# Routing the first four tiles as one group, and W1's subtraction moved from GpSimd to VectorE

## The chip, the cores and the metric

The kernel runs on one core of a Trainium2 chip. Its metric is the device time of one execution in microseconds (us); the time given is the median of several executions. VectorE (DVE), ScalarE (ACT), GpSimd (POOL), TensorE (PE) and SyncE (SP, which issues most loads) run their own instruction queues and wait for one another by semaphores.

## What is computed

128 graphs of 128 nodes with 128 features pass a message-passing layer and then a mixture-of-experts layer, in float32:

```
x   = x + relu(LN(x) @ W_upd + (adj^T @ (LN(x) @ W_msg)) / deg + bias)     # per graph
xf  = LN(x)                                                               # 16384 tokens of 128
p   = softmax(xf @ gate_w + gate_b)                                       # 8 experts
top-2 experts a, b of each token, with weights p_a, p_b
out = x + sum over e in {a, b} of p_e * (gelu(xf @ W1[e] + b1[e]) @ W2[e] + b2[e])
```

LN is a layer norm with no gain or shift, deg the number of in-neighbours, and W1[e] is 128x256.

## The kernel before

**First stage.** A tile is 4 graphs, and there are 32. Tile k goes through: statistics of x (line 718, eight tiles ahead), normalisation on ScalarE (L591, three ahead), transposes and the projection by both weight matrices on TensorE (L1157, L1167, one ahead), copies of the result to SBUF on ScalarE (L604), aggregation over the adjacency on TensorE (L1182), and on VectorE the degrees (L779 to L785), the mean messages (`pre`, L792) and the new x (`pay_early` or `pay_late`, L800), each for tile k in loop step k. The new x is transposed (L1174) and multiplied by the gate's weights (L1191), and its own statistics are taken (L809). The order on each engine is written out by hand in loops over k from -9 to 32. The norm's few small operations (`norm`, seven on VectorE and two on ScalarE) run in a step k that ends a group of `NORM_GROUPS` or of `ROUTE_GROUPS`, on the columns of both.

**Routing.** When a group of `ROUTE_GROUPS` is complete, its tokens are routed: `route(j, i)` for i from 1 to 27, some 28 VectorE operations on tiles as wide as the group has graphs (top two of eight experts, the pair's number, a running count of the members of each of 28 pairs), with two exponentials on ScalarE (`take_powers`, `take_second_power`) and four small matmuls on TensorE (`place`). `route_share` spreads them over the loop steps of the next group's tiles by `SHARES`: a following group of four tiles takes steps 1 to 9, 10 to 18 and 19 to 27 in its first three tiles. `routes(...)` calls between the other work of a step take one routing step each, and `routes(ROUTE)` at the end of a loop step takes what is left of the share. Before the change the groups are 1, 1, 2, five of 4 and four of 2. So the group of tile 0 is routed in loop step 1, that of tile 1 in steps 2 and 3, that of tiles 2 and 3 in steps 4 to 6, that of tiles 4 to 7 in steps 8 to 10.

**Scatter.** A group's last routing step (L945) lets GpSimd scatter its rows to an internal DRAM tensor, sorted by pair of experts: one indirect DMA for each graph (L560), 128 in all.

**W1.** The second stage multiplies by W1 as a rounded part and a rest. The raw W1 (128 partitions x 2048) is loaded by SyncE (L421), ScalarE rounds it in loop step 3 (L664, semaphore `w1_hi_ready`), and the rest is a subtraction of 128x2048 (L548, `w1_lo_ready`), which before the change stands in GpSimd's queue ahead of the scatters of tile 2, behind those of tiles 0 and 1. SyncE stores both parts to DRAM (L435) after the x load of tile 18, which waits for tile 6's result; GpSimd in step 16 and VectorE in step 20 wait for that store, as `pay_late` shares its memory.

**Second stage.** After the last scatter (`scattered`), 91 tiles of 256 slots are loaded back (L463) and go through norm (L1094), transposes, two products and the sum of both experts' results (L1102 to L1127), and are scattered to the output (L572).

The constants `goes_on` hold one piece for each size of group in `SIZES`, and the semaphore counts of all engines follow from `ROUTE_GROUPS`.

Of the kernel before, what the change touches and what calls it, by code (L numbers as in the profile page):

```python
# [5 lines left out]
F32 = mybir.dt.float32  # L6
# [4 lines left out]
ALU = mybir.AluOpType  # L11
# [8 lines left out]
H = 256  # L20
# [17 lines left out]


NORM_GROUPS = [1, 1, 2] + 7 * [4]  # L40
ROUTE_GROUPS = [1, 1, 2] + 5 * [4] + 4 * [2]
SIZES = sorted(set(ROUTE_GROUPS))
MOST = 4 * G
STATS_AHEAD = 8
# [37 lines left out]
def firsts(groups):  # L82
    return [sum(groups[:i]) for i in range(len(groups))]


NORM_FIRST = firsts(NORM_GROUPS)
ROUTE_FIRST = firsts(ROUTE_GROUPS)


def group_of(first, k):  # L90
    return max(i for i, f in enumerate(first) if f <= k)
# [26 lines left out]

NORM_SLOTS = [k for k in range(BEGIN, TILES) if norm_ends(k) is not None or ends(ROUTE_GROUPS, k) is not None]


def norm_part(k):

    n1 = G * NORM_GROUPS[norm_ends(k)] if norm_ends(k) is not None else 0
    n2 = G * ROUTE_GROUPS[ends(ROUTE_GROUPS, k)] if ends(ROUTE_GROUPS, k) is not None else 0
    return slice(MOST - n1, MOST + n2)


def route_share(k):

    if k <= 0:
        return None
    j = group_of(ROUTE_FIRST, k - 1) if k < TILES else len(ROUTE_GROUPS) - 1
    if k < TILES and k > 0:
# [3 lines left out]
        j = own - 1  # L138
        n, i = ROUTE_GROUPS[own], k - ROUTE_FIRST[own]
    else:  # L140
# [19 lines left out]
def gnn_moe(nc, x, adj, w_msg, w_upd, gnn_bias, gate_w, gate_b, w1, b1, w2, b2, out, scratch, w1_dram):  # L160
# [5 lines left out]
    with ctx:  # L166
# [88 lines left out]
        w1_raw = sb("w1_raw", [P, E, H], of=stage)  # L255
        w1_block = sb("w1_block", [P, E, W1_ROW], F32R, of=stage)
# [64 lines left out]
        w1_in = sem("w1_in")  # L321
        w1_hi_ready = sem("w1_hi_ready")
        w1_lo_ready = sem("w1_lo_ready")
# [170 lines left out]
        @block.gpsimd  # L494
        def _(pool):
            nc.gpsimd.memset(mean_of[:], 1.0 / P)
            nc.gpsimd.memset(ident[:], 0.0).then_inc(blank, 1)
            nc.gpsimd.memset(h_rows[:, :, :, 2 * P:], 1.0)
            pool.wait_ge(blank, 1)
            nc.gpsimd.affine_select(out=ident[:], in_=ident[:], compare_op=ALU.not_equal, fill=1.0, base=0,  # L500
                                    pattern=[[-1, P]], channel_multiplier=1).then_inc(consts_ready, 1)

            nc.gpsimd.memset(not_before_16[:], -1.0).then_inc(blank, 1)
            nc.gpsimd.memset(goes_on[:], 1.0).then_inc(blank, 1)
            nc.gpsimd.memset(ones_16[:], 1.0)
            pool.wait_ge(blank, 3)
            nc.gpsimd.affine_select(out=not_before_16[:], in_=not_before_16[:], compare_op=ALU.is_ge, fill=0.0, base=0,
                                    pattern=[[-1, P]], channel_multiplier=1)
            for n in SIZES:
                nc.gpsimd.memset(goes_on_for(n).rearrange("p (c s) -> p c s", s=G * n + 1)[:, :, 0:1], 0.0)  # L510
            nc.gpsimd.iota(rank[:], [[0, MOST], [-1, E]], base=E, channel_multiplier=0,
                           allow_small_or_imprecise_dtypes=True)
            nc.gpsimd.iota(base_16[:, 0], [[TOKENS, NP]], base=0, channel_multiplier=0,
                           allow_small_or_imprecise_dtypes=True)
            nc.gpsimd.iota(base_16[:, 1], [[SLOTS, NP]], base=0, channel_multiplier=0,
                           allow_small_or_imprecise_dtypes=True)
            for a in range(E - 1):
                at = PAIRS.index((a, a + 1))
                nc.gpsimd.iota(pair_code[:, at:at + E - 1 - a], [[-1, E - 1 - a]], base=E * (E - a) + E - a - 1,
                               channel_multiplier=0, allow_small_or_imprecise_dtypes=True)  # L520
            nc.gpsimd.iota(pay_early[:, :, TOKEN].bitcast(I32), [[P, EARLY]], base=0, channel_multiplier=1)\
              .then_inc(consts_ready, 1)
            nc.gpsimd.memset(table[:, 0], 1.0)
            nc.gpsimd.memset(table[:, 2], 0.0).then_inc(blank, 1)
            nc.gpsimd.memset(table[:, 3], 1.0).then_inc(blank, 1)
            nc.gpsimd.memset(zeros[:], 0.0)

            nc.gpsimd.iota(base_row[:], [[REGION, NP]], base=0, channel_multiplier=0,
                           allow_small_or_imprecise_dtypes=True)
            nc.gpsimd.iota(tile_col[:], [[0, 1]], base=0, channel_multiplier=1, allow_small_or_imprecise_dtypes=True)  # L530
            nc.gpsimd.iota(slot_col[:], [[1, SUB]], base=0, channel_multiplier=SUB,
                           allow_small_or_imprecise_dtypes=True)

            pool.wait_ge(blank, 5)
            for a in range(E - 1):
                at = PAIRS.index((a, E - 1))
                if a < E - 2:
                    nc.gpsimd.memset(table[:, 2, at:at + 1], 1.0)
                last = nc.gpsimd.memset(table[:, 3, at:at + 1], float(a + 2 - (E - 1)) if a < E - 2 else 0.0)
            last.then_inc(plan_consts, 1)  # L540

            for j, n in enumerate(ROUTE_GROUPS):
                for k in range(ROUTE_FIRST[j], ROUTE_FIRST[j] + n):
                    if k == 2:

                        pool.wait_ge(w1_hi_ready, 1)
                        pool.wait_ge(w1_in, 3 * 16)
                        nc.gpsimd.tensor_tensor(w1_block[:, :, H:2 * H], w1_raw[:], w1_block[:, :, 0:H].bitcast(F32),  # L548
                                                ALU.subtract).then_inc(w1_lo_ready, 1)
                    if k == EARLY // G - 4:  # L550
                        pool.wait_ge(w1_stored, 16)
                        nc.gpsimd.iota(pay_late[:, :, TOKEN].bitcast(I32), [[P, GRAPHS - EARLY]], base=EARLY * P,
                                       channel_multiplier=1).then_inc(late_tokens, 1)
                    if k == 0:
                        pool.wait_ge(consts_ready, 2)
                    if k == EARLY // G:
                        pool.wait_ge(late_tokens, 1)
                    pool.wait_ge(route_step, ROUTE * (j + 1))
                    for g in range(G * k, G * k + G):
                        pool.indirect_dma_start(scratch, bass.IndirectOffsetOnAxis(rows_at[:, g:g + 1], 0), pay(g),  # L560
                                                None, bounds_check=NP * REGION - 1, oob_is_err=False)\
                            .then_inc(scattered, 16)

            pool.wait_ge(fill_ready, 1)
            pool.wait_ge(plan_consts, 1)
            _, fill_at = nc.values_load_multi_w_load_instructions(
                fill_row[0:1, ACT_FILLS:], engines=[mybir.EngineType.Pool], min_val=0, max_val=NP * REGION - SLOTS)

            for t in range(PTILES):
                pool.wait_ge(result_ready, t + 1)  # L570
                for s in range(SUB):
                    pool.indirect_dma_start(out_rows, bass.IndirectOffsetOnAxis(out_at[:, t % OUT_RING, s:s + 1], 0),  # L572
                                            result[:, t % OUT_RING, s], None, bounds_check=TOKENS - 1,
                                            oob_is_err=False).then_inc(out_stored[t % OUT_RING], 16)
                if ACT_FILLS + t < NP:
                    fill(pool, fill_at[t], ACT_FILLS + t)
# [123 lines left out]
        def _(dve):  # L700
            nc.vector.memset(by_pair(members, 0)[:, :, 0], 0.0).then_inc(running_clear, 1)

            def centre_weights():
                dve.wait_ge(mean_done, 1)
                nc.vector.tensor_tensor(w_c[:], w_all[:], ps_place[:, 0:2 * P + E], ALU.subtract).then_inc(w_c_ready, 1)

                dve.wait_ge(w_c_ready, 1)
                dve.wait_ge(bias_in, 16)
                nc.vector.scalar_tensor_tensor(w_c[:, 0:P], bias_rows[:], 1.0 / P, w_c[:, 0:P], ALU.mult, ALU.add)\  # L709
                  .then_inc(w_c_ready, 1)  # L710
# [237 lines left out]
            for k in range(BEGIN, TILES + 1):  # L948
# [3 lines left out]
                def routes(count):  # L952

                    nonlocal step
                    for _ in range(count):
                        if step < behind:
                            route(routed, step)
                            step += 1
# [44 lines left out]
                norm(k, 5)  # L1003
                if k == BEGIN + 2:
                    centre_weights()
                routes(ROUTE)


# [299 lines left out]
```

## Time and profile before

| | before |
|---|---|
| median of 3 runs | 588.44 us (587.18 to 589.05) |
| profiled execution | 586.07 us |
| its span, first to last instruction | 584.40 us |
| granted TensorE clock, mean | 0.938 |
| VectorE busy | 507.8 us (87%) |
| TensorE busy | 498.9 us (85%) |
| GpSimd busy | 333.3 us (57%) |
| ScalarE busy | 330.5 us (57%) |

The profile is that of one execution. Its own time lies 1.67 us above its span and 2.37 us below the median of the runs. Busy shares are means over the two stages, whose limits differ.

### The profile page before, as it was taken

The page shows a single profiled execution, that of the slowest core. Times are in us where ns is not written, and L with a number is a line of the kernel's source. Part 1 is how long each engine was busy: PE and PEld are TensorE (multiplying, and loading weights), DVE is VectorE, ACT ScalarE, POOL GpSimd, SP SyncE. Part 2 cuts the span into 40 slices and gives each one's busy share as a digit, 9 for nine tenths or more (in the row PEclk, how much of TensorE's full clock was granted, in tenths as well). Part 3 has the DMA queues.
Part 4 walks back from the last instruction along what each step waited for, and adds up shares of the span by engine and source line. Part 5 has one row for each costly group of instructions (what it writes and reads, how often), then busy time and mean ns, then how long its engine had stood idle before and what let it go on. Part 6 is the DMA issues. An engine that isn't in the chain of part 4 may idle for free.

```text
span 584.4 us, 15580 instructions
## 1 busy us (share of the span) xinstructions
PE 498.9 (85%) x3810; PEld 464.4 (79%) x3810; DVE 507.8 (87%) x2137; ACT 330.5 (57%) x800; POOL 333.3 (57%) x372
## 2 busy tenths in 40 slices
PE   3778888889888772059999999999999999999993
PEld 2657777677776562049999999999999999999993
DVE  5899999999999998149899989999989999989993
ACT  4947778787776621025555555555555555555551
POOL 3025225677777776706776555555555555555555
PEclk9987999999998965569999999999999999999997
DMA  8946664445211111659988678878878877777730
GB/s 223 244 143 199 195 169 139 121 143 151 70 49 52 53 52 52 185 145 271 279 257 237 199 209 252 224 220 237 242 225 241 239 223 213 223 207 235 211 85 0
DMA packets 92904, 103.99 MB, mean 178 GB/s; under 512 B 14036, under 2 KB 63726, under 8 KB 92817
## 3 DMA queue, kind: packets, MB, share of 16 engines
q1 hardware_dynamic: 80064, 82.24, 50.7%
q0 software_dynamic: 10592, 19.06, 9.5%
q10 hardware_dynamic: 2160, 1.70, 0.9%
q8 instruction: 34, 0.56, 0.4%
q14 instruction: 54, 0.43, 0.3%
HBM read 79.90 MB, written 26.56 MB: 182 GB/s over the span
## 4 chain that ended last, share of the span: by engine, by line
DVE 68%; issue 14%; DVEq 4%; PE 3%; DMA 2%; POOL 2%; SPq 2%; ACT 2%; POOLq 1%; ACTq 0%
DVE with_low L1102 8%; DVE xn L1094 8%; DVE plus_low L1122 7%; DVE with_both L1107 7%; DVE pre L792 6%; DVE xt_lo L1086 4%; DVE st L809 3%; DVE st L718 3%; DVE result L1127 2%; DVE pay_early L800 2%; DVEq L1107 2%; DVE pay_late L800 1%; DVE first L867 1%; POOL out L572 1%; DMA pay_c<-scratch 1%
## 5 line engine op out<-in xcount | busy, mean ns | idle before, releaser
L572 POOL DMA_INDIRECT out<-result,out_at x182 | 184.8, 1015 | 140.1 <-DVE result L1127 101.5
L1269 PE MATMUL ps_y<-w_all,gel 128*128 x1456 | 177.0, 275 | 0.0
L1269 PEld LDWEIGHTS ps_y<-w_all,gel 128*128 128x128 f32 x1456 | 170.1, 192 | 0.0
L686 ACT ACTIVATE gel<-ps_hid,w_s 128x256 f32<-128x256 f32 x364 | 142.7, 474 | 38.5 <-PE ps_hid L1260 38.1
L560 POOL DMA_INDIRECT scratch<-pay_early,rows_at x80 | 83.8, 1048 | 88.6 <-issue 49.6
L1258 PE MATMUL ps_hid<-xt_hi,w_s 128*128 128x256 f32 x364 | 111.9, 308 | 0.4 <-DVE xt_lo L1086 0.4
L679 ACT ACTIVATE xt_hi<-ps_xt 128x256 fp32r<-128x256 f32 x91 | 35.0, 384 | 129.1 <-PE ps_xt L1246 128.9
L1259 PE MATMUL ps_hid<-xt_lo,w_s 128*128 128x256 f32 x364 | 102.9, 283 | 0.0
L1260 PE MATMUL ps_hid<-xt_hi,w_s 128*128 128x256 f32 x364 | 102.8, 282 | 0.0
L1107 DVE SCALAR_TENSOR_TENSOR with_both<-b_rows,pay_c,with_low 128x128 f32<-128x128 f32 x182 | 56.3, 349 | 25.0 <-DVE with_low L1102 24.9
L1258 PEld LDWEIGHTS ps_hid<-xt_hi,w_s 128*128 128x128 f32 x364 | 69.1, 190 | 4.7 <-DVE xt_lo L1086 1.0
L1259 PEld LDWEIGHTS ps_hid<-xt_lo,w_s 128*128 128x128 f32 x364 | 69.3, 190 | 0.0
L1260 PEld LDWEIGHTS ps_hid<-xt_hi,w_s 128*128 128x128 f32 x364 | 69.1, 190 | 0.0
L1094 DVE TENSOR_SCALAR xn<-pay_c 128x128 f32<-128x128 f32 x182 | 54.1, 339 | 16.3 <-DMA pay_c<-scratch 16.3
L1167 PE MATMUL ps_h<-w_c,xt 128*128 128x256 f32 x256 | 66.8, 408 | 1.1 <-DVE w_c L709 1.1
L1127 DVE SCALAR_TENSOR_TENSOR result<-ps_y,pay_c,plus_low 128x128 f32<-128x128 f32 x182 | 55.5, 347 | 3.2
L560 POOL DMA_INDIRECT scratch<-pay_late,rows_at x48 | 47.2, 984 | 17.5 <-issue 16.0
L1167 PEld LDWEIGHTS ps_h<-w_c,xt 128*128 128x128 f32 x256 | 50.3, 207 | 7.9 <-ACT xt L598 1.5
L1102 DVE SCALAR_TENSOR_TENSOR with_low<-b_rows,pay_c 128x128 f32<-128x128 f32 x182 | 56.0, 347 | 0.3 <-issue 0.3
L1122 DVE SCALAR_TENSOR_TENSOR plus_low<-ps_y,pay_c,with_both 128x128 f32<-128x128 f32 x182 | 54.9, 343 | 0.3 <-PE ps_y L1269 0.3
L591 ACT ACTIVATE xn<-xs,shift,rstd 128x128 f32<-128x128 f32 x128 | 52.4, 483 | 1.2 <-DVE shift L770 1.2
L1246 PE MATMUL ps_xt<-ident,xn 128*128 128x128 f32 x182 | 35.4, 278 | 18.9 <-DVE xn L1094 18.9
(159 smaller groups left out, 712.4 us busy)
## 6 DMA issues: line engine op xcount, KB each, us to landing
w_s<-w_dram SPq DMA_DIRECT2D x182, 257.0 KB
pay_c<-scratch SPq DMA_DIRECT2D x91, 133.0 KB
xs<-in_x SPq DMA_DIRECT2D x32, 256.0 KB, 3.8
adjs<-in_adj SPq DMA_DIRECT2D x32, 256.0 KB, 4.3
out<-result,out_at POOLq DMA_INDIRECT x182
w_dram<-w_block SPq DMA_DIRECT2D x1, 2056.0 KB, 11.1
scratch<-zeros POOLq DMA_DIRECT2D x14, 133.0 KB, 3.6
scratch<-zeros ACTq DMA_DIRECT2D x11, 133.0 KB, 4.0
```

The lines of the kernel that those rows point to most:

```text
L560: pool.indirect_dma_start(scratch, bass.IndirectOffsetOnAxis(rows_at[:, g:g + 1], 0), pay(g), None, bounds_check=NP * REGION - 1, oob_is_e ...
L572: pool.indirect_dma_start(out_rows, bass.IndirectOffsetOnAxis(out_at[:, t % OUT_RING, s:s + 1], 0), result[:, t % OUT_RING, s], None, boun ...
L686: last = nc.scalar.activation(gel[:, t % 2, HC * i + c], ps_hid[:, t % 2, i, c], ACT.Gelu, bias=bias[:, c:c + 1])
L1094: last = nc.vector.tensor_scalar(xn2[:, t % 2, s], held[:, s, 0:P], held[:, s, RSTD:RSTD + 1], held[:, s, SHIFT:SHIFT + 1], ALU.mult, ALU.add)
L1102: last = nc.vector.scalar_tensor_tensor(with_low[:, s], b2_rows[:, bass.ds(a * P, P)], held[:, s, W_LOW:W_LOW + 1], held[:, s, 0:P], ALU.m ...
L1107: last = nc.vector.scalar_tensor_tensor(with_both[:, t % 2, s], b2_rows[:, bass.ds(b * P, P)], held[:, s, W_HIGH:W_HIGH + 1], with_low[:, ...
L1122: last = nc.vector.scalar_tensor_tensor(plus_low[:, s], ps_y[t % 2][:, s, 0], held[:, s, W_LOW:W_LOW + 1], with_both[:, t % 2, s], ALU.mul ...
L1167: last = nc.tensor.matmul(ps_h[:, g], xt1[:, k % 2, g], w_c[:, 0:2 * P], start=True, stop=True)
L1258: nc.tensor.matmul(to, hi, xt_hi[:, t % 2], start=True, stop=False)
L1259: nc.tensor.matmul(to, hi, xt_lo[:, t % 2], start=False, stop=False)
L1260: last = nc.tensor.matmul(to, lo, xt_hi[:, t % 2], start=False, stop=True)
L1269: last = nc.tensor.matmul(ps_y[t % 2][:, s, i], gel[:, t % 2, HC * i + c, s * P:s * P + P], w2_all[:, c, bass.ds(e * P, P)], start=c == 0, ...
```

## The change

`ROUTE_GROUPS` begins with a group of 4 in place of 1, 1 and 2, so tiles 0 to 3 are routed together, in loop steps 4 to 6 by the rules above, and `SIZES` is [2, 4] in place of [1, 2, 4]. The subtraction of W1 goes from GpSimd's queue to VectorE's, into loop step 5, behind the norm's part and ahead of the last `routes(ROUTE)`.

```
-ROUTE_GROUPS = [1, 1, 2] + 5 * [4] + 4 * [2]
+ROUTE_GROUPS = 6 * [4] + 4 * [2]
...
 # gpsimd
             for j, n in enumerate(ROUTE_GROUPS):
                 for k in range(ROUTE_FIRST[j], ROUTE_FIRST[j] + n):
-                    if k == 2:
-
-                        pool.wait_ge(w1_hi_ready, 1)
-                        pool.wait_ge(w1_in, 3 * 16)
-                        nc.gpsimd.tensor_tensor(w1_block[:, :, H:2 * H], w1_raw[:], w1_block[:, :, 0:H].bitcast(F32),
-                                                ALU.subtract).then_inc(w1_lo_ready, 1)
...
 # vector
                 norm(k, 5)
                 if k == BEGIN + 2:
                     centre_weights()
+                if k == 5:
+
+                    dve.wait_ge(w1_hi_ready, 1)
+                    dve.wait_ge(w1_in, 3 * 16)
+                    nc.vector.tensor_tensor(w1_block[:, :, H:2 * H], w1_raw[:], w1_block[:, :, 0:H].bitcast(F32),
+                                            ALU.subtract).then_inc(w1_lo_ready, 1)
                 routes(ROUTE)
```

## Rows read from the trace of the kernel before

**Rows 1.** The page: busy us of each engine, share of the span, instructions.

```profile
PE 498.9 (85%) x3810; PEld 464.4 (79%) x3810; DVE 507.8 (87%) x2137; ACT 330.5 (57%) x800; POOL 333.3 (57%) x372
```

**Rows 2.** Stretches: us; busy PE, PEld, DVE, ACT, POOL; PE clock, DMA share, GB/s.

```profile
161.65:247.43 85.78, 51.60 (x285) 41.87 (x284) 68.74 (x330) 35.45 (x83) 63.73 (x64) 0.75 0.24 73
251.10:584.40 333.30, 319.84 (x2730) 315.25 (x2730) 291.36 (x1092) 177.56 (x455) 192.88 (x196) 0.98 0.74 212
```

**Rows 3.** GpSimd in order of time: start, us, instruction, idle before and releaser.

```profile
52.22 4.21 POOL L548 TENSOR_TENSOR w_block<-w_raw,w_block 128x2048 fp32r<-128x2048 f32 x1
68.00 0.99 POOL L560 DMA_INDIRECT scratch<-pay_early,rows_at  x1 [11.58 <-DVE pay_early L945]
...
91.96 0.97 POOL L560 DMA_INDIRECT scratch<-pay_early,rows_at  x1 [13.46 <-DVE pay_early L945]
...
161.65 0.99 POOL L560 DMA_INDIRECT scratch<-pay_early,rows_at  x1 [1.52 <-DVE pay_early L945]
...
228.58 0.98 POOL L560 DMA_INDIRECT scratch<-pay_late,rows_at  x1 [3.16 <-issue]
...
246.46 0.97 POOL L560 DMA_INDIRECT scratch<-pay_late,rows_at  x1 [0.30 <-issue]
```

**Rows 4.** The same from one tile's first L792 to the next's: tiles 1, 4, 7 to 11.

```profile
23.75:33.15 9.40, 6.90 (x43) 5.90 (x42) 8.78 (x56) 5.97 (x17) 0.00 (x0) 0.88 0.82 215
...
46.97:57.73 10.76, 9.08 (x44) 7.39 (x42) 10.52 (x33) 7.65 (x16) 8.44 (x5) 0.79 0.71 220
...
67.90:73.25 5.35, 4.74 (x32) 4.19 (x32) 4.42 (x21) 4.59 (x11) 4.24 (x4) 1.00 1.06 338
73.25:80.18 6.93, 6.58 (x43) 5.88 (x44) 6.69 (x34) 6.18 (x16) 4.13 (x4) 1.00 0.97 267
80.18:86.20 6.02, 4.11 (x31) 3.54 (x30) 5.99 (x26) 4.04 (x9) 0.00 (x0) 1.00 0.33 92
86.20:91.85 5.65, 5.18 (x36) 4.11 (x35) 5.54 (x26) 4.06 (x10) 0.00 (x0) 1.00 0.32 96
91.85:96.47 4.62, 4.00 (x28) 3.38 (x26) 4.34 (x21) 3.73 (x8) 3.60 (x4) 1.00 0.34 99
```

**Rows 5.** VectorE in order of time in tile 4's routing: start, us, instruction.

```profile
51.56 0.22 DVE L864 TENSOR_REDUCE key<-keys 128x8 f32<-128x64 f32 x1
51.81 4.71 DVE L867 TENSOR_TENSOR first<-keys,key 128x64 f32<-128x64 f32 x1
```

**Rows 6.** TensorE in order of time: start, us, instructions, idle before and releaser.

```profile
26.61 1.13 PE L1182 MATMUL ps_agg<-h_rows,adjs 128*128 128x129 f32 x8 [0.30 <-issue]
...
43.41 0.66 PE L1174 MATMUL ps_t<-ident,pay_early 128*128 128x128 f32 x4 [2.31 <-DVE pay_early L800]
...
47.42 3.62 PE L1167 MATMUL ps_h<-w_c,xt 128*128 128x256 f32 x8
...
59.65 0.65 PE L1174 MATMUL ps_t<-ident,pay_early 128*128 128x128 f32 x4 [3.30 <-DVE pay_early L800]
...
63.01 1.89 PE L1167 MATMUL ps_h<-w_c,xt 128*128 128x256 f32 x8
...
71.29 1.13 PE L1182 MATMUL ps_agg<-h_rows,adjs 128*128 128x129 f32 x8 [0.30 <-issue]
...
76.37 1.13 PE L1182 MATMUL ps_agg<-h_rows,adjs 128*128 128x129 f32 x8 [0.30 <-issue]
```

**Rows 7.** SyncE's issue of tile 12's x, and x's landing times.

```profile
28.08 0.51 SPq L407 DMA_DIRECT2D xs<-in_x  x1
...
DMA to landing us min/median/max: 2.9/3.8/7.8
```

**Rows 8.** Groups of instructions: shapes, count, busy us, mean ns, idle before.

```profile
L664 ACT ACTIVATE w_block<-w_raw 128x2048 fp32r<-128x2048 f32 x1 | 1.9, 1898 | 0.0
...
L800 DVE SCALAR_TENSOR_TENSOR pay_early<-pre,xs 128x512 f32<-128x512 f32 x20 | 13.8, 691 | 0.4
...
L705 DVE TENSOR_TENSOR w_c<-w_all,ps_place 128x264 f32<-128x264 f32 x1 | 0.4, 421 | 0.0
```

## The prediction

> **What bounds the kernel now.** I read the page's busy shares first. VectorE is busy 87% of the span and TensorE 85% [rows 1], so near to each other that they can't both be the limit all the time. I cut the span into its stages. In the second stage (251.10 to 584.40) TensorE is busy 319.84 of 333.30 us [rows 2]. Nothing of the change reaches into it, since a row's place in the scratch depends on graph and partition and not on how tiles are grouped. It can only start earlier or later.
>
> Its start waits for the last scatter on GpSimd. That one starts at 246.46 [rows 3], and from 161.65 on GpSimd hardly waits: 64 scatters in 85.78 us [rows 2], 1.34 us each. The scatter at 161.65 was let go by VectorE's last routing step of tiles 16 to 19 [rows 3]. Before that GpSimd waits for VectorE at each group, 13.46 us ahead of 91.96 [rows 3]. So VectorE's time up to 161.65 moves the end one for one, and every later release moves with it.
>
> Next I cut VectorE's time by tile, each stretch running from the first instruction of line 792 of one tile to that of the next [rows 4]. Tiles 8 to 11 take 6.93, 6.02, 5.65 and 4.62 us with 16 graphs being routed. The early tiles stand out: 9.40 for tile 1, 13.82 for tiles 2 and 3 (33.15 to 46.97), and 10.76 for tile 4. Tiles 1 to 3 carry the routings of the groups of one. In tile 4 the stall is one instruction: L867 takes 4.71 us where its neighbours of the same width take 0.22 [rows 5]. It begins at 51.81 and lasts until GpSimd's subtraction, 52.22 plus 4.21, is over [rows 3]. VectorE stood still behind GpSimd. The Trainium skill (SBUF — State Buffer, "SBUF: two separate sides") says that the two share a port pair as an exclusive lock which one instruction holds to its end; the row agrees.
>
> **The change part by part.** I place each tile's L792 anew. Tile 1 stays at 23.75, since nothing ahead of them changes by more than the width of a few small operations.
>
> *Tiles 1 to 3, routing gone.* Gone are 27 steps each for tile 0 (in tile 1's stretch) and tile 1 (in tiles 2 and 3), two rounds of scaling, the norm round of tile 1, which only routing needed, and on TensorE two rounds of placing. VectorE is then no longer the limit. The loop of ScalarE and TensorE is: TensorE's aggregations of tiles 8 and 9 start at 71.29 and 76.37, 5.08 apart, with 4.42 of work for VectorE in tile 7's stretch of 5.35 [rows 6, 4]. Tile 2's aggregation starts at 26.61 in this trace already, and tile 8's at 71.29 has L792 at 73.25, 1.96 later [rows 6, 4]. So tile 2 comes at 28.57 instead of 33.15, tile 3 at 33.65 and tile 4 at 38.73 instead of 46.97: 8.24 us won. ScalarE's rounding of W1 (1.90 [rows 8]) still comes after tile 3's norm; some 0.7 of it falls into ScalarE's own short waits, and it shifts the chain to the next aggregation by about 1.2 (an estimate); VectorE works 6.93 in that stretch against a loop of 5.08, so 1.85 of cover is there. Uncovered it would cost 1.2.
>
> *Loads.* x of tile 12 is issued at 28.08 and needed by VectorE about 38; loads land in 3.8 us in the middle, 7.8 at most [rows 7]. W1 is issued ahead of it and needed about 38. Both fit; the later x loads wait for tiles that are now finished earlier.
>
> *Tile 4.* It now carries steps 1 to 9 at 16 graphs, as tile 8 does: 6.93 in place of 10.76 [rows 4]. Of the 3.83 won, 4.49 is the stall (4.71 less 0.22), against it stands the dearer routing. Tile 5 at 38.73 + 6.93 = 45.66.
>
> *Tile 5, the subtraction.* The stretch is tile 9's 6.02 plus the subtraction, which stands behind all steps of the tile and ahead of tile 6's degrees and means, for which TensorE and then ScalarE wait. No VectorE instruction of 2048 columns is in the trace. L705 with 264 columns takes 0.421 and L800 with 512 takes 0.691 [rows 8], 1.09 ns a column; from there 0.69 + 1536 x 0.00109 = 2.36. From below, ScalarE's 1.90 for the same width; from above GpSimd's 4.21 for the same operation [rows 8, 3]. I take 2.36, as the nearest rows are VectorE's own. By the skill's figure (VectorE: DVE Perf Modes, "the perf-mode tier table", 2293 ns for a float32 tensor_tensor of 2048) it would be 2.29 and the result 0.07 better; nothing here shows it. Tile 6 at 45.66 + 6.02 + 2.36 = 54.04. Both waits of the subtraction are over (the rounding ends near 42). GpSimd has nothing to scatter at that moment, so VectorE can't be held by it nor hold it. On GpSimd the 4.21 that go were idle time (11.58 of waiting follow them [rows 3]) and are worth nothing but the stall.
>
> *Tiles 6 and 7.* Tile 10's 5.65 and tile 11's 4.62 [rows 4]; TensorE and ScalarE have caught up by then, as they had there. Tile 7 at 59.69, tile 8 at 64.31 instead of 73.25.
>
> *Scatters.* Tiles 0 to 3 are now 16 scatters in a row from about 59.7, not 4, 4 and 8. At 16 x 1.34 = 21.4 us they end at 81.1; the next group is ready at 91.96 - 8.94 = 83.0. No backlog is carried on. SP's store of W1 (after tile 6) moves with the tiles and waits for nothing new.
>
> Sum: 8.24 in tiles 1 to 3; tiles 4 to 7 took 26.28 (46.97 to 73.25) and take 6.93 + 8.38 + 5.65 + 4.62 = 25.58, 0.70 less. That is 8.94, say 9.0 us. The profiled execution took 586.07 (span 584.40): 577.1. It lies 2.4 below the median of the runs, 588.44; on the scale of that median the forecast is 579.4.
>
> **Rivals.**
> 1. *TensorE's clock falls in the new gap.* Tile 9's stretch has 4.11 of TensorE's work in 6.02; with the subtraction it is 4.11 in 8.38, idle half of it. In tile 4's stretch, after a wait of 2.31 before 43.41, the projection took 3.62 and the granted clock was 0.79 (part of the time at 1.2 GHz in place of 2.4); after a wait of 3.30 before 59.65 it took 1.89 [rows 4, 6]. So it is open. Lost would be 3.62 - 1.89 = 1.73 in the projection and as much again in the slow transposes and aggregation around it at most, less tile 6's slack over the loop (5.65 - 5.08 = 0.57): 1.2 to 2.9, in the middle 2: 581.4. The Trainium skill (TensorE: Matmul & The Clock Gate, "HAM oscillation") has the clock fall to half when TensorE idles between bursts, which is this mechanism; the low clock of tile 4's stretch agrees.
> 2. *More is won.* If the subtraction takes 1.90, and if the hitch of 3.16 us before the scatter at 228.58 [rows 3], which nothing explains, is shorter: 0.5 to 3 more, 577.
> 3. *The gain is given back.* goes_on shrinks by 140 columns of 2 bytes, so all that lies behind it in SBUF moves by some 280 bytes, and the second stage starts in another phase with its loads. It would need 9.0 / 333.3 = 2.7% there to come out even: 588.4. Against it: TensorE is busy 96% of that stage.
> 4. *GpSimd becomes the bound, and it is slower.* It starts its first scatter at 59.7, no sooner than tile 6's end, and still has all 128 to do. They end before 247.43 if they average less than (247.43 - 59.7) / 128 = 1.47 us. The last 64 took 1.34 each [rows 2]. If bursts of 16 from the start made it 1.5, the end would be 251.7, 4.3 later: 592.7.
>
> **How the numbers follow.** Chances: forecast 0.62 (578.3 to 580.6), rival 1 0.20, rival 2 0.08, rival 3 0.05, rival 4 0.05. The first three are faster: 0.90. A measurement of this kernel can tell 0.3%, about 1.8 us, from no change; rival 3 is within it, 0.05, and rival 4 beyond, 0.05. The range takes in the forecast, most of rival 1, and the subtraction up to GpSimd's own rate (4.21 - 2.36 = 1.85 more, 581.3): 577.5 to 583.0.
>
> **What would show it.** Stretches between the L792 of tiles 1 to 3 near 5.1; no VectorE instruction near 4.7 us and tile 4's stretch near 6.9; the subtraction near 2.3 us on VectorE and tile 5's stretch near 8.4; first scatter near 60 and the second group's start near 83, with VectorE as releaser; last scatter near 237.5; the second stage 333 long. I would be wrong if tiles 1 to 3 stay above 6 (loads or a slow TensorE), if the subtraction costs 4, if GpSimd never waits for VectorE after its first scatter, or if the second stage changes its length.

## The result

| | before | changed |
|---|---|---|
| median, first comparison (4 executions each) | 587.81 us (586.19 to 589.05) | 579.87 us (577.30 to 581.46) |
| ratio, 95% interval | | 0.9862 (0.9818 to 0.9907) |
| profiled execution | 586.07 us | 580.00 us |
| its span | 584.4 us | 578.3 us |
| last scatter of the first stage starts | 246.46 [rows 3] | 240.46 |

The change is 7.94 us faster by the medians; 579.4 was forecast, 9.0 less. The profiled executions differ by 6.07, and that difference is the one to explain first. The page of the changed kernel, busy us of each engine, against [rows 1]:

```profile
PE 497.5 (86%) x3802; PEld 463.0 (80%) x3802; DVE 498.2 (86%) x2071; ACT 329.9 (57%) x794; POOL 328.2 (57%) x370
```

66 instructions and 9.6 us of busy time have gone from VectorE (the stall counted as busy), and only 6.1 us of the span. To see where, here are the stretches of the changed kernel, cut at the first `pre` (now line 786) of each tile: tile 1 to tile 8, to be held against [rows 4]. Columns: the stretch, its length, busy us of PE, PEld, DVE, ACT and POOL, TensorE's granted clock, DMA share, GB/s.

```profile
24.47:29.56 5.09, 4.74 (x32) 4.19 (x32) 4.08 (x21) 4.54 (x12) 0.00 (x0) 1.00 0.87 199
29.56:34.65 5.09, 4.75 (x32) 4.19 (x32) 4.44 (x20) 4.33 (x10) 0.00 (x0) 1.00 0.95 263
34.65:39.74 5.09, 4.75 (x32) 4.19 (x32) 4.43 (x22) 4.33 (x10) 0.00 (x0) 1.00 0.38 111
39.74:46.65 6.91, 5.48 (x38) 4.91 (x39) 6.67 (x33) 6.65 (x14) 0.00 (x0) 1.00 0.52 147
46.65:54.88 8.23, 7.42 (x44) 5.47 (x42) 8.20 (x28) 6.46 (x14) 0.00 (x0) 1.00 0.63 196
54.88:60.51 5.63, 3.73 (x24) 3.72 (x24) 5.52 (x26) 2.65 (x6) 0.00 (x0) 0.78 0.47 147
60.51:67.06 6.55, 6.52 (x31) 5.35 (x29) 4.43 (x21) 3.70 (x8) 5.00 (x5) 0.67 1.06 335
67.06:73.99 6.93, 6.32 (x41) 5.64 (x42) 6.69 (x33) 6.18 (x17) 5.10 (x7) 1.00 0.62 187
```

Tiles 2 and 3 take 5.09 each, tile 4 6.91, tile 5 8.23 and tile 6 5.63, where the prediction had 5.08, 6.93, 8.38 and 5.65. Tile 7 takes 6.55 where it had 4.62: there the granted clock is 0.67, and TensorE is busy the whole stretch. And tile 1 starts at 24.47, not 23.75, and takes 5.09 where the prediction had 4.82 (28.57 less 23.75), so tile 2 comes 0.99 late. These two, 1.93 and 0.99, less 0.17 gained in the tiles between, are the 2.75 between the 8.94 forecast and the 6.19 by which tile 8 moved (73.25 to 67.06).

TensorE in tiles 6 and 7 (start, us, instruction, idle before), against [rows 6]:

```profile
56.79 0.66 PE L1174 MATMUL ps_t<-ident,pay_early 128*128 128x128 f32 x4 [1.91 <-DVE pay_early L794]
...
58.29 1.72 PE L1191 MATMUL ps_gate<-w_c,xt 128*128 128x8 f32 x8
...
60.75 3.62 PE L1167 MATMUL ps_h<-w_c,xt 128*128 128x256 f32 x8
```

After the 1.91 us wait for tile 6's x, behind the subtraction, the gate products take 1.72 in place of 0.96 to 1.01 and the projection 3.62 in place of 1.89: TensorE runs part of tiles 6 and 7 at the lower of its two levels. VectorE, the subtraction and the operation that had been stalled (L867, now L861):

```profile
45.01 0.29 DVE L861 TENSOR_TENSOR first<-keys,key 128x128 f32<-128x128 f32 x1
...
51.91 2.27 DVE L1004 TENSOR_TENSOR w_block<-w_raw,w_block 128x2048 fp32r<-128x2048 f32 x1
```

GpSimd, against [rows 3]:

```profile
60.84 1.13 POOL L554 DMA_INDIRECT scratch<-pay_early,rows_at  x1 [55.18 <-issue]
...
85.79 0.97 POOL L554 DMA_INDIRECT scratch<-pay_early,rows_at  x1 [4.20 <-DVE pay_early L939]
...
155.38 0.99 POOL L554 DMA_INDIRECT scratch<-pay_early,rows_at  x1 [1.52 <-DVE pay_early L939]
...
222.56 0.98 POOL L554 DMA_INDIRECT scratch<-pay_late,rows_at  x1 [3.16 <-issue]
...
240.46 0.97 POOL L554 DMA_INDIRECT scratch<-pay_late,rows_at  x1 [0.30 <-issue]
```

The first 16 scatters leave 4.20 us of waiting before the second group (85.79), so no backlog is carried. The wait of 3.16 us before the scatter at 222.56, near the end, is the one that stood at 228.58 before. From tile 8's stretch to the last scatter it is 173.40 us (67.06 to 240.46), and 173.21 before (73.25 to 246.46): what happens by tile 8 arrives whole. The two stages as in [rows 2]:

```profile
155.38:241.43 86.05, 49.65 (x285) 40.45 (x284) 68.43 (x330) 35.59 (x83) 63.97 (x64) 0.77 0.24 74
244.95:578.30 333.35, 319.99 (x2730) 314.86 (x2730) 291.23 (x1092) 177.87 (x455) 192.48 (x196) 0.98 0.73 212
```

The second stage is 333.35 long, 333.30 before.

### The profile page after: what moved, and what is told of

Its sections match the earlier page's. It is cut to its first block, busy times and chain, and to the rows that moved or that the text cites. A ratio compares the mean times of both kernels' runs of the same rounds, so it can differ in the third digit from the quotient of the medians.

```text
span 578.3 us, 15478 instructions
## 1 busy us (share of the span) xinstructions
PE 497.5 (86%) x3802; PEld 463.0 (80%) x3802; DVE 498.2 (86%) x2071; ACT 329.9 (57%) x794; POOL 328.2 (57%) x370
## 4 chain that ended last, share of the span: by engine, by line
DVE 65%; issue 14%; PE 7%; DVEq 4%; ACT 3%; DMA 2%; POOL 2%; SPq 1%; POOLq 1%; ACTq 0%
DVE with_low L1102 8%; DVE plus_low L1122 7%; DVE xn L1094 7%; DVE with_both L1107 7%; DVE pre L786 5%; DVE xt_lo L1086 5%; DVE st L803 3%; DVE st L712 3%; DVE result L1127 2%; PE ps_h L1167 2%; DVEq L1107 2%; DVE pay_early L794 2%; ACT xn L585 1%; DVE pay_late L794 1%; POOL out L566 1%
```

## The experiments

Each was timed against the kernel before on its own chip. "Tile k" is the stretch of tile k as above. Experiments 1 to 8 ran on one chip in two sets, 1 to 4 (the kernel before: 588.53) and 5 to 8 (589.32), and 9 to 12 on another chip (589.66). Medians of different sets differ by what the kernel before differs too, so across sets the ratios are the fairer comparison; in the second set experiment 7 (580.20) stands for the changed kernel. The intervals of versions less than 3 us apart overlap; what tells those apart is the stretches of their profiles.

### 1. The change again

No edit.

> The changed kernel once more, on the chip that the others of this call share. Theory A (VectorE up to tile 16 sets the end, every tile placed as in the prediction, TensorE's clock falls once in tile 6's stretch and costs 1.9 us): about 8 us below the kernel before, tiles 1 to 4 5.09 apart, tile 7's stretch 6.5. Theory B (the slow projection after the subtraction was chance): tile 7's stretch is 4.6 in this execution and the gain is near 9.9.

578.06 (577.61 to 580.97), ratio 0.9824 (0.9785 to 0.9863). The executions were 577.61, 577.95, 577.98, 578.13, 580.13 and 580.97. The profiled one took 577.98. Its tiles 6 and 7, its last scatter, and TensorE there:

```profile
53.95:59.59 5.64, 4.24 (x30) 3.29 (x31) 5.53 (x26) 3.41 (x8) 0.00 (x0) 1.00 0.46 145
59.59:64.22 4.63, 3.93 (x28) 3.31 (x26) 4.34 (x22) 3.66 (x8) 3.38 (x4) 1.00 1.08 336
```

```profile
237.60 0.97 POOL L554 DMA_INDIRECT scratch<-pay_late,rows_at  x1 [0.30 <-issue]
```

```profile
45.89 2.96 PE L1167 MATMUL ps_h<-w_c,xt 128*128 128x256 f32 x8
...
55.86 0.66 PE L1174 MATMUL ps_t<-ident,pay_early 128*128 128x128 f32 x4 [0.93 <-DVE pay_early L794]
...
59.23 1.89 PE L1167 MATMUL ps_h<-w_c,xt 128*128 128x256 f32 x8
```

Here the clock held in tile 7 and the prediction's path came out to a tenth: tile 8 at 64.22 (forecast 64.31), last scatter at 237.60 (237.5). A slow projection did occur, 2.96 at 45.89, but in tile 5, where the subtraction gives TensorE room: tile 5 took 8.22 all the same, so the low clock cost nothing there. It even shortened the gap behind the subtraction, since TensorE's work of tile 5 ended later: TensorE waited 0.93 at 55.86, where it had waited 1.91 in the first profile. Theory B holds for this execution, theory A for the first; the times fall into two groups 2 to 3 us apart.

### 2. The groups alone

```
                 for k in range(ROUTE_FIRST[j], ROUTE_FIRST[j] + n):
+                    if k == 0:
+                        pool.wait_ge(w1_hi_ready, 1)
+                        pool.wait_ge(w1_in, 3 * 16)
+                        nc.gpsimd.tensor_tensor(w1_block[:, :, H:2 * H], w1_raw[:], ..., ALU.subtract)
...
-                if k == 5:    # VectorE's subtraction
```

> Only the groups are changed; the subtraction stays on GpSimd, alone in its queue ahead of all scatters, so it runs as soon as ScalarE has rounded W1, in tile 4's stretch. Theory A (GpSimd's instruction holds VectorE to its end): one VectorE instruction of tile 4's routing lasts about 4.5 us, tile 4's stretch is 11.2, tile 5's 6.0, and the kernel is 4.3 - 2.3 = 2.0 us slower than the changed one, about 6 below the kernel before. Theory B (the 4.71 us had another cause): no long instruction, and 2.3 us faster than the changed kernel.

581.07, ratio 0.9857 (0.9820 to 0.9893), 3.0 above experiment 1. GpSimd's subtraction and the VectorE instruction beside it, and tile 4:

```profile
41.71 4.21 POOL L547 TENSOR_TENSOR w_block<-w_raw,w_block 128x2048 fp32r<-128x2048 f32 x1 [36.07 <-ACT w_block L663]
```

```profile
41.78 4.17 DVE L765 SCALAR_TENSOR_TENSOR mean_scaled<-sum,rstd 128x16 f32<-128x16 f32 x1
```

```profile
38.96:49.88 10.92, 7.26 (x38) 6.55 (x39) 10.68 (x33) 7.09 (x14) 4.21 (x1) 0.81 0.63 189
```

The stall moved with the subtraction, which now stands ahead of all scatters: another instruction, of 16 columns and 0.17 us elsewhere, now lasts 4.17 and ends with GpSimd's. Tile 4 takes 10.92 and tile 8 comes at 66.58, 2.36 after experiment 1. Theory A is right; grouping alone, with a stall left in, gives 7.5 us of medians.

### 3. The subtraction alone

The edit on VectorE and GpSimd of the change, with `ROUTE_GROUPS = [1, 1, 2] + 5 * [4] + 4 * [2]`.

> Only the subtraction is moved to VectorE, in loop step 5; the groups are 1, 1 and 2 as before. Theory A: the stall of 4.49 goes and 2.27 comes, so 2.2 us less than the kernel before, with tiles 1 and 2 at 9.4 and 8.4 as before; up to 1.9 of it can be lost if TensorE's clock falls behind the subtraction. Theory B (the grouping gives nothing, the stall is all of the gain): 6 to 8 us less, like the whole change.

586.19, ratio 0.9960 (0.9935 to 0.9985): 2.3 below the kernel before. Tiles 4 and 5:

```profile
47.08:53.36 6.28, 5.41 (x40) 4.85 (x40) 6.04 (x33) 6.25 (x13) 4.30 (x4) 1.00 0.48 144
53.36:60.72 7.36, 7.06 (x44) 5.59 (x42) 7.33 (x27) 6.04 (x15) 0.00 (x0) 1.00 0.88 272
```

Tile 4 falls from 10.76 to 6.28 (4.48, the stall of 4.49) and tile 5 rises from 5.15 to 7.36 (2.21, the subtraction of 2.27). Tiles 1 to 3 stay at 9.40 and 13.88. Theory A. The two parts add up: 7.5 + 2.3 = 9.8 against 10.5 for both in the same set.

### 4. The subtraction in four pieces

```
-                if k == 5:
+                if 4 <= k <= 7:
+                    part = slice(2 * (k - 4), 2 * (k - 4) + 2)
...
+                    nc.vector.tensor_tensor(w1_block[:, part, H:2 * H], w1_raw[:, part],
+                                            w1_block[:, part, 0:H].bitcast(F32), ALU.subtract)
```

> The changed kernel with the subtraction in four pieces of two experts (128x512 each, about 0.6 us) at the end of loop steps 4 to 7. Theory A (the clock fell because one piece of 2.27 us leaves TensorE idle in one gap): no projection of 3.6 us in tiles 5 to 8, tile stretches of tile 4 to 7 about 7.5, 6.6, 6.2, 5.2, and 1.8 us faster than the changed kernel in an execution where that one loses its clock. Theory B (the clock falls whatever the gaps, by the light load of these tiles): as long as the changed kernel or 0.2 longer.

578.60 (577.50 to 581.43), ratio 0.9826 (0.9787 to 0.9864), as experiment 1. In its profile all projections of tiles 5 to 8 take 1.89 and tiles 4 to 7 take 7.40, 6.62, 6.23 and 5.26, as theory A had them; the last:

```profile
59.06:64.32 5.26, 3.78 (x29) 3.24 (x28) 4.97 (x23) 3.82 (x9) 4.04 (x5) 1.00 0.13 43
```

But the profile of experiment 1 kept its clock in tile 7 too, and one of the six executions took 581.43 here as well. It doesn't tell the theories apart.

### 5. The subtraction twice

```
                     nc.vector.tensor_tensor(w1_block[:, :, H:2 * H], ...).then_inc(w1_lo_ready, 1)
+                    dve.wait_ge(w1_lo_ready, 1)
+                    nc.vector.tensor_tensor(w1_block[:, :, H:2 * H], ...).then_inc(w1_lo_ready, 1)
```

> The changed kernel with the subtraction done twice on VectorE in loop step 5, the second writing the same values over the first. Theory A (every microsecond of VectorE ahead of tile 16 moves the end): the second lasts 2.27, waits for the first, and the last scatter and the whole come 2.3 us later than in the changed kernel (237.6 there at its best), and up to 1.9 more where TensorE's clock falls in tile 6. Theory B (something else sets the pace of tiles 5 to 8): less than 1 us.

583.52 (582.37 to 584.58), ratio 0.9912 (0.9883 to 0.9941). VectorE, and tile 5:

```profile
52.67 2.27 DVE L1004 TENSOR_TENSOR w_block<-w_raw,w_block 128x2048 fp32r<-128x2048 f32 x1
54.97 2.29 DVE L1007 TENSOR_TENSOR w_block<-w_raw,w_block 128x2048 fp32r<-128x2048 f32 x1
```

```profile
47.42:57.97 10.55, 7.41 (x44) 5.47 (x42) 10.48 (x29) 6.46 (x14) 0.00 (x0) 1.00 0.47 148
```

Tile 5 takes 10.55, 2.33 more than with one: VectorE's time there is paid in full. The whole is 3.3 above experiment 7, the change's times in the same set, and 5.5 above experiment 1 in the other; 2.3 was expected, up to 1.9 more with the clock. In this profile another 1.67 came at the start (tile 1 at 25.24 for 23.57, after a projection of 3.21 at 19.33), and tile 7 took 5.01 for 4.63; the last scatter was at 241.87, 4.27 later than in experiment 1. The profile of one execution doesn't say whether the other five lost the same.

### 6. GpSimd's subtraction in eight pieces

As experiment 2, with `for e in range(E)` around a subtraction of `w1_block[:, e, H:2 * H]` each.

> The groups changed, the subtraction on GpSimd ahead of all scatters, in eight pieces of one expert (128x256). Theory A (GpSimd's instruction holds any VectorE instruction for its whole length): the pieces take about 0.6 us each, VectorE gets one instruction in between two of them, several VectorE instructions of 0.6 to 0.8 us in tile 4's stretch, the stall in sum as long as with one piece or longer, and the time of the version with the groups alone, about 3 above the change. Theory B (only VectorE instructions with two SBUF operands are held): the statistics with one operand pass, and tile 4's stretch is shorter than 10 us.

578.36 (577.56 to 583.09), ratio 0.9838 (0.9802 to 0.9875): below the one piece of experiment 2 by 2.7 in the medians and by 1.1 in the ratios. GpSimd's eight pieces together, and VectorE beside them:

```profile
41.57 5.52 POOL L548 TENSOR_TENSOR w_block<-w_raw,w_block 128x256 fp32r<-128x256 f32 x8 [35.93 <-ACT w_block L664]
```

```profile
41.64 0.72 DVE L766 SCALAR_TENSOR_TENSOR mean_scaled<-sum,rstd 128x16 f32<-128x16 f32 x1
42.28 0.28 DVE L718 BATCH_NORM_STATS2 st<-xs 128x6 f32<-128x128 f32 x1
42.49 0.47 DVE L770 TENSOR_SCALAR shift<-mean_scaled 128x16 f32<-128x16 f32 x1
...
45.89 0.70 DVE L871 SCALAR_TENSOR_TENSOR rest<-first,below 128x128 f32<-128x128 f32 x1
```

The statistics pass at their usual 0.28 while pieces run. Held are L766 (0.72 for 0.17), L770 (0.47 for 0.15), L848, L860 and L871; each ends within 0.2 of the end of a piece. The pieces in turn take 5.52 together, where the one took 4.21. Tile 4 takes 8.80, 1.89 over the changed kernel's 6.91: less than the 4.01 of one piece, and less than the 2.27 of the subtraction on VectorE. Theory B, but not quite as stated: L770 has one tensor operand in SBUF and was held too. The rule of the Trainium skill that the loser waits out one whole instruction (SBUF — State Buffer, "SBUF: two separate sides") agrees: shorter instructions, shorter waits.

The gain in tile 4 did not all reach the end of the stage. Tile 8 came at 63.89, 0.33 sooner than in experiment 1, and the last scatter at 239.10, 1.50 later. From the scatter at 152.65 on, the last 64 took 86.45 us, for 85.09 in experiment 1; in experiment 12, the other version with pieces, they took 86.54. Why is open.

### 7. The old layout

```
-        goes_on = sb("goes_on", [P, NP * sum(G * n + 1 for n in SIZES)], BF16)
+        goes_on = sb("goes_on", [P, NP * sum(G * n + 1 for n in [1, 2, 4])], BF16)
```

> The changed kernel with goes_on at its old size, so that all tensors behind it lie where they lay before the change. Theory A (the place in SBUF is worth nothing): the time of the changed kernel, 578 to 580, second stage from last scatter to end 338 to 339 us. Theory B (the shift costs in the second stage, rival 3): that stage comes back to the 337.9 of the kernel before, about 1 us faster.

580.20 (577.24 to 581.86), ratio 0.9844 (0.9812 to 0.9876): the change's times. From the last scatter's start to the end of the span it is 339.64 here, 337.84 and 338.80 in the first two profiles of the changed kernel and 337.94 before. That the longest of these belongs to the old layout is the opposite of theory B; nothing speaks for the layout.

### 8. Two groups of two

```
-ROUTE_GROUPS = 6 * [4] + 4 * [2]
+ROUTE_GROUPS = [2, 2] + 5 * [4] + 4 * [2]
```

> The changed kernel with the first four tiles as two groups of 2. Theory A (VectorE's routing work is what the grouping saves): tiles 2 and 3 now carry 27 steps at 8 graphs and take about 2 to 2.5 us more than the 5.09 of the loop between them twice, tiles 4 to 6 the same at 8 graphs in place of 16, 2 us less; in sum 2 to 3 us slower than the change, 5 to 6 faster than before. Theory B (earlier scatters help the end): as fast as the change or faster, as the first scatter comes some 18 us earlier.

581.75 (581.01 to 582.77), ratio 0.9879 (0.9851 to 0.9907), 1.6 above experiment 7 in the same set and 3.7 above experiment 1 in the other. Tiles 2 and 3, and the first scatter:

```profile
28.62:37.75 9.13, 7.97 (x48) 6.34 (x48) 8.57 (x43) 7.04 (x17) 0.00 (x0) 1.00 0.68 192
37.75:43.59 5.84, 3.94 (x21) 3.94 (x22) 5.66 (x32) 2.83 (x8) 0.00 (x0) 0.71 0.32 91
```

```profile
43.91 1.13 POOL L554 DMA_INDIRECT scratch<-pay_early,rows_at  x1 [38.26 <-issue]
```

The routing of tiles 0 and 1 costs 4.79 over the loop's 5.09 twice, and the first scatter, 16 us sooner than at best with one group (59.9), buys nothing. Tiles 4 to 6, with 8 graphs, took 18.63 in sum for 20.78 in experiment 1. Theory A in direction. In the profile tile 8 came at 69.71, 5.49 after experiment 1: 4.79 less 2.15 for the routing, as expected, and 2.86 in tile 7, which took 7.49 with a projection of 3.62. Here tile 0 was early (18.49): a slow tile 7 does not need a slow start.

### 9. The change a third time

No edit.

> The changed kernel once more, as the partner of the three others on this chip. Its executions so far fall into two groups, near 577.9 and near 580.6. Theory A (the clock of TensorE falls or not in the start and in tile 6, and the two go together): two groups again, the profile belongs to the group of its own time: tile 0's L792 at 18.5 with a last scatter near 237.6, or at 19.4 with one near 240.5. Theory B (the groups are chance): times between the two, no such link.

579.66 (577.33 to 581.98), ratio 0.9828 (0.9802 to 0.9854). The profiled execution, 580.63, is a twin of the very first: tile 0's `pre` at 19.37, and

```profile
56.65 0.66 PE L1174 MATMUL ps_t<-ident,pay_early 128*128 128x128 f32 x4 [1.90 <-DVE pay_early L794]
...
60.75 3.62 PE L1167 MATMUL ps_h<-w_c,xt 128*128 128x256 f32 x8
```

The profiles of the change and of the one version with the same instructions up to tile 7:

| profile | its time | tile 0 at | wait behind the subtraction | tile 7 | last scatter |
|---|---|---|---|---|---|
| changed kernel | 580.00 | 19.34 | 1.91 | 6.55 | 240.46 |
| experiment 7 | 581.86 | 19.48 | 1.90 | 6.86 | 240.56 |
| experiment 9 | 580.63 | 19.37 | 1.90 | 6.70 | 240.37 |
| experiment 1 | 577.98 | 18.50 | 0.93 | 4.63 | 237.60 |

A late tile 0, a wait of 1.9 and a slow tile 7 went together each time. Theory A for the link, on four profiles, and how the start and tile 7 hang together is open; single executions lie between the groups too (579.01, 579.12).

### 10. TensorE kept busy ahead of tile 6

```
+                wait(pe, xt2_ready, k)
+                if k == 6:
+                    keep_busy(8)      # 8 transposes of the identity into ps_t2
                 pe.wait_ge(x2_ready, k + 1)
-                wait(pe, xt2_ready, k)
```

> The changed kernel with 8 transposes of the identity on TensorE (into a bank that nobody reads at the time) while it waits for tile 6's x behind the subtraction. Theory A (the gap of 0.9 to 1.9 us lets the clock fall): projection of tile 8 takes 1.89 and tile 7's stretch 4.6 to 5.1 in the profile; the slower group of executions comes down by about 1.9, so the median is 0 to 1.5 lower than the partner's. Theory B (the fall has been decided earlier, by the light load of tiles 4 and 5): as the partner, slow group included.

577.64 (577.08 to 578.41 in five executions), ratio 0.9796 (0.9776 to 0.9817), 2.0 below its partner, experiment 9. TensorE:

```profile
54.90 1.04 PE L1151 MATMUL ps_t<-ident 128*128 128x128 f32 x8
55.80 0.66 PE L1180 MATMUL ps_t<-ident,pay_early 128*128 128x128 f32 x4
...
59.17 1.89 PE L1171 MATMUL ps_h<-w_c,xt 128*128 128x256 f32 x8
```

With work for nothing added, the kernel was faster: none of its five executions took over 578.41, and five of the partner's six took over 579. This speaks for theory A. But the intervals of the two ratios overlap, and the profile doesn't test it: it is a twin of experiment 1's, with tile 0 at 18.45 and a slow projection of 3.21 at 45.78 in tile 5, and such an execution kept its clock in tile 7 without the transposes too.

### 11. Kept busy at the start as well

The edit of 10, and `keep_busy(14)`, `(4)` and `(3)` ahead of TensorE's waits for the weights, the first normalised tile and the centred weights.

> As the one before, and with 14, 4 and 3 such transposes in TensorE's waits ahead of the first tile's products. Theory A: tile 0's L792 at 18.5 or earlier in each execution, first projections at 1.9 instead of 3.4 us, and all executions in the lower group near 578 or 1 us below it. Theory B: ScalarE sets the pace of the start, so tile 0 comes at 18.5 at best, and the clock falls later all the same.

577.53 (576.37 to 578.66), ratio 0.9798 (0.9777 to 0.9820), as experiment 10. Tile 0 came at 18.48 and the first projection still took 3.62. The start doesn't gain; theory B there. TensorE behind the subtraction:

```profile
53.83 1.04 PE L1151 MATMUL ps_t<-ident 128*128 128x128 f32 x8
55.84 0.66 PE L1184 MATMUL ps_t<-ident,pay_early 128*128 128x128 f32 x4 [0.97 <-DVE pay_early L794]
...
59.20 1.89 PE L1175 MATMUL ps_h<-w_c,xt 128*128 128x256 f32 x8
```

This profile is the better test of rival 1. The projections of tile 5 took 1.89 each (45.45 and 51.12), as in the executions that lost their clock, so without the transposes the wait would be some 2 us long (1.04 + 0.97, an estimate). With them it is 0.97, the projection takes 1.89 and tile 7 4.62: theory A for tile 7. No profile shows the transposes together with a late tile 0. With experiment 10, none of ten executions took over 578.66.

### 12. Pieces on GpSimd and TensorE kept busy

Edits of 6 and 11 together.

> The candidate for a faster version: the change's groups, the subtraction on GpSimd in eight pieces of 128x256, and the added transposes. With the pieces VectorE lost 1.9 us in tile 4 in place of 2.27 in tile 5. Theory A (the waits of both kinds add up): 0.4 below the one before, near 577. Theory B (GpSimd's scatters take what is won, as the last scatter came at 239.1 with the pieces): as the partner or 1 slower.

579.76 (578.18 to 582.37), ratio 0.9825 (0.9802 to 0.9847). Slower than 10 and 11 by 2.1 and 2.2 in the medians, though the intervals overlap. TensorE in its profile, which is that of the slowest execution:

```profile
49.79 0.71 PE L1184 MATMUL ps_t<-ident,pay_early 128*128 128x128 f32 x4 [2.31 <-DVE pay_early L800]
...
54.48 3.16 PE L1175 MATMUL ps_h<-w_c,xt 128*128 128x256 f32 x8
```

With the pieces VectorE's delay lies in tile 4, TensorE waits 2.31 there instead, and the clock fell ahead of the added transposes. The projection of 3.16 then makes the placing of the first group late: VectorE's product with it waited 2.23, and tile 6 took 7.98. In this execution neither gain was kept: the gap has to be filled where it is. What the other four lost no profile shows; the longer run of last scatters (see experiment 6) may be part of it.

## Why the prediction was right, and where it was not

**VectorE up to tile 16 sets the end.** Right. From tile 8 to the last scatter it is 173.2 to 173.4 us before, after and in experiment 1. In the other profiles it is 172.9 to 174.1, and 175.2 and 175.4 in the two with pieces on GpSimd. In the whole set the rest of the span is 337.6 to 339.6 long, up and down by 1 us with no tie to any edit.

**The stall.** Right. It is GpSimd's instruction, whichever VectorE instruction it meets (experiments 2 and 6), and its removal is worth 4.48 in tile 4 (experiment 3). Which of the two began first does not follow from the recorded starts: VectorE's instruction starts 0.41 ahead of GpSimd's in the kernel before (51.81 and 52.22) and 0.07 behind it in experiment 2; both times it ends within 0.1 of it.

**Tiles 1 to 3 at the loop of 5.08.** Right: 5.06 to 5.09 in both profiles, with VectorE at 4.08 to 4.44 of work. That ScalarE's rounding of W1 would slip under tile 4 was right too: the next aggregation waited 1.38 to 1.39 in the changed kernel's profiles, where the usual is 0.30, and tile 4 took 6.91.

**The subtraction.** 2.36 forecast, 2.27 measured; its second copy cost 2.33 in tile 5. The Trainium skill's 2293 ns (VectorE: DVE Perf Modes, "the perf-mode tier table") was nearer than the row it was weighed against.

**"Tiles 6 and 7: TensorE and ScalarE have caught up by then."** This step failed in the profiled execution. Tile 7 took 6.55 for 4.62, since TensorE had waited 1.91 behind the subtraction and then ran its products at the low level. That was rival 1, priced at about 2; it cost 1.93. Rival 1 had the idle time in tile 5, though, with TensorE busy 4.11 of 8.38; measured were 7.42 of 8.23, and the gap came behind it, in tile 6 (3.73 of 5.63). It decides in some executions and not in others, and with transposes in the gap it did not appear (the profile of experiment 11, the ten times of 10 and 11).

**"Tile 1 stays at 23.75."** It failed there as well: 24.47. In the slow start the first aggregation took 2.06 where it takes 1.13 in experiment 1. No edit of the change touches it, and it appears or not by execution.

**Rivals 2, 3 and 4.** Of rival 2 neither part came: the subtraction took 2.27, not 1.90, and the wait of 3.16 before one of the last scatters stayed (3.16 to 3.30 in every profile). GpSimd waited for VectorE ahead of each of the groups up to tiles 16 to 19, so rival 4's backlog did not come. The second stage kept its length, and the old layout changed nothing.

**The sum.** 8.94 was forecast. The execution without either loss had its last scatter 8.86 earlier, and took 8.09 less in all (577.98, where 577.1 was forecast), as what follows the last scatter was 0.86 longer; the first had it 6.00 earlier. By medians the gain is 7.9, 10.5 and 10.0 in the three comparisons. That the first median came out 0.5 from the forecast of 579.4 is in part luck: it mixes executions with the losses and without (577.30 to 581.46). That the last two gains are above 8.94 isn't explained by any one profile: the kernel before has low-clock stretches of its own (0.79 in tile 4), and its executions spread over 585.3 to 592.2.

## What to carry to other kernels

Ask of each long instruction on GpSimd what VectorE does at that time: one of 4.2 us held a VectorE instruction of 0.17 for 4.17, and in eight pieces the tile lost only 1.9, though the last scatters then took 1.4 longer. Small groups at the start of a pipeline cost their whole fixed work on the engine that sets the pace; 7.5 us here went with them, although the first scatter came 27 us later (33.48 before, 60.84 after). When work is moved onto the bounding engine in one block, look at what stands idle behind it: in the three profiles where TensorE waited 1.9 us behind it, tile 7 took as much again (1.93 to 2.24) through the clock.

## What was not expected of the hardware

- With eight transposes nobody reads (1.04 us) the kernel was 2.0 us faster by the medians (577.64 for 579.66), and its spread over the executions fell from 4.65 to 1.33.
- A slow projection in tile 5 cost nothing and went with a fast tile 7: it shortened TensorE's wait behind the subtraction from 1.91 to 0.93.
- Beside a GpSimd subtraction in pieces, VectorE's statistics ran at their usual 0.28 us while a TENSOR_SCALAR with one SBUF operand of 16 columns took 0.47 for 0.15.
- The slow start (first aggregation 2.06 for 1.13) and the slow tile 7 came together in three profiles and stayed away together in the fourth.
